# A gated graph layer on one core: the sigmoid of r and z in two parts, r's in PSUM

**Profile.** The page is one execution under the profiler, slowest core; times in us unless marked ns, Lnnn a source line. Parts: engine busy times, 40 slices in busy tenths (PEclk is TensorE's granted clock), DMA queues, the critical chain, the costliest instruction groups (busy, mean ns, idle before and its releaser), DMA issues.

```text
span 526.5 us, 10668 instructions
## 1 busy us (share of the span) xinstructions
PE 497.6 (95%) x2951; PEld 445.0 (85%) x2951; DVE 470.2 (89%) x1077; ACT 420.3 (80%) x791; POOL 384.9 (73%) x368
## 2 busy tenths in 40 slices
PE   8997789999999999999999999999999999999992
PEld 3785668988899988988989888998889889899892
DVE  4896689899998999899998999999998999988867
ACT  4857668888888888888888888888888888887772
POOL 2876657787788778877877777888778778876535
PEclk9998999999999999999999999999999999999997
DMA  8210203122221112222111212221112222101111
GB/s 300 89 52 18 63 6 104 44 71 70 72 71 51 50 40 70 70 70 70 54 59 37 59 70 70 70 69 51 47 43 70 70 70 70 50 23 39 41 41 60
DMA packets 20261, 33.42 MB, mean 63 GB/s; under 512 B 2256, under 2 KB 6992, under 8 KB 20240
## 3 DMA queue, kind: packets, MB, share of 16 engines
q1 hardware_dynamic: 19872, 32.38, 19.1%
q10 hardware_dynamic: 288, 0.52, 0.4%
q0 software_dynamic: 80, 0.26, 0.1%
HBM read 24.77 MB, written 8.39 MB: 63 GB/s over the span
## 4 chain that ended last, share of the span: by engine, by line
PE 44%; DVE 38%; issue 12%; ACT 2%; DMA 1%; DVEq 1%; POOL 1%; POOLq 0%; ACTq 0%
PE alpha L410 13%; PE y_bank L410 9%; PE p_bank L447 9%; PE beta L410 8%; DVE mix L1540 6%; DVE masks L1474 5%; PE gamma L410 4%; DVE shared L1506 3%; DVE shared L1545 3%; DVE out_rows L1462 2%; DVE mix L1493 2%; DVE shared L1518 2%; DVE mix L1480 2%; DVE stats L1485 1%; DVE shared L1499 1%
## 5 line engine op out<-in xcount | busy, mean ns | idle before, releaser
L447 PE MATMUL p_bank<-y_hi,masks 128*128 128x256 f32 x256 | 69.6, 294 | 11.4 <-DVE y_lo L1549 4.6
L1900 POOL TENSOR_TENSOR shared<-x_rows,shared 128x512 f32<-128x512 f32 x28 | 36.3, 1298 | 50.1 <-ACT shared L1060 50.1
L447 PEld LDWEIGHTS p_bank<-y_hi,masks 128*128 128x128 f32 x256 | 48.4, 189 | 21.8 <-DVE y_lo L1549 10.7
L447 PE MATMUL p_bank<-y_lo,masks 128*128 128x256 f32 x256 | 66.8, 283 | 0.0
L1892 POOL TENSOR_TENSOR x_lo<-x_f,x_hi 128x1024 fp32r<-128x1024 f32 x27 | 65.2, 2415 | 0.0
L1474 DVE TENSOR_SCALAR masks<-adj_in 128x256 fp32r<-128x256 int32 x108 | 51.2, 474 | 0.7 <-issue 0.2
L1895 POOL TENSOR_TENSOR y_lo<-shared,y_hi 128x512 fp32r<-128x512 f32 x28 | 40.6, 1451 | 14.6 <-ACT y_hi L1051 14.3
L447 PEld LDWEIGHTS p_bank<-y_lo,masks 128*128 128x128 f32 x256 | 48.6, 190 | 1.3
L410 PE MATMUL y_bank<-wd_hi,x_hi 128*128 128x512 f32 x112 | 47.2, 421 | 1.4 <-DVE wd_lo L1512 1.2
L1004 ACT ACTIVATE p_bank<-p_bank,ratio 128x256 f32<-128x256 f32 x112 | 44.8, 439 | 0.0
L410 PE MATMUL y_bank<-wd_lo,x_hi 128*128 128x512 f32 x112 | 44.6, 398 | 0.0
(11 more groups left out here) (315 smaller groups left out, 1787.1 us busy)
## 6 DMA issues: line engine op xcount, KB each, us to landing
x_f<-in_xT SPq DMA_DIRECT2D x32, 256.0 KB, 2.6
x_rows<-in_x SPq DMA_DIRECT2D x32, 256.0 KB, 2.7
out<-shared SPq DMA_DIRECT2D x31, 256.0 KB, 2.0
adj_in<-in_adjT SPq DMA_DIRECT2D x32, 128.0 KB, 2.0
shared<-in_wgT SPq DMA_DIRECT2D x2, 576.0 KB, 6.2
shared<-in_wdT ACTq DMA_DIRECT2D x2, 256.0 KB, 5.2
vec_rows<-in_vectors SPq DMA_DIRECT2D x1, 512.0 KB, 6.5
shared<-in_wgT SPq DMA_DIRECT2D x2, 192.0 KB, 6.9
```

The costliest lines, as they stand in the source:

```text
L447: last = nc.tensor.matmul(p_bank[:, b * H:(b + 1) * H], masks[:, k % 2, g, d, :], part[:, g, d * H:(d + 1) * H], start=first, stop=(part i ...
L1900: nc.gpsimd.tensor_tensor(from_n[:, :], x_rows[:, m % 2, :, :].rearrange("p g f -> p (g f)"), n_sb[:, :], ALU.subtract).then_inc(from_read ...
```

**Timings so far.**

| What | Value |
|---|---|
| Median of 3 runs | 527.69 us (527.12 to 528.52) |
| The profiled execution: time, span | 528.25 us, 526.5 us |
| Busy: TensorE, VectorE, ScalarE, GpSimd | 95%, 89%, 80%, 73% |
| Granted TensorE clock, mean | 0.991 |
| L1474 VectorE, one mask, mean of 108 | 474 ns |
| L1046 ScalarE, sigmoid of r and z, 128x1024, mean of 28 | 1,052 ns |
| L1060 ScalarE, tanh, 128x512 from SBUF to SBUF, mean of 28 | 629 ns |
| L1057 ScalarE, idle ahead of it until a product in alpha is done | 18.3 us |

**Computes.**

```python
mask = (adj[None] == labels[:, None, None, None])             # 4 labels
weight = mask / (sum(mask, -1) + EPS)
agg = einsum('dbmn,bnh->bmdh', weight, hid).reshape(B, N, D * H)
out = relu(agg @ Wd.T + bd)
r = sigmoid(out @ Wri.T + bri + hid @ Wrh.T + brh)
z = sigmoid(out @ Wzi.T + bzi + hid @ Wzh.T + bzh)
n = tanh(out @ Wni.T + bni + r * (hid @ Wnh.T + bnh))
out = (1 - z) * n + z * hid
return (out - mean) / sqrt(var + LN_EPS) * gamma + beta
```

**Modification.** The one sigmoid over r and z becomes two instructions. r's is written to the PSUM bank `mix`, under the new semaphore `r_ready`, as soon as C11 and C21 are there and the normalized rows of the pair before have left `mix` (`result_ready`). z's is written to `rz_sb` as before and no longer waits for `rn_ready`. VectorE's multiply then reads r in `mix` and the hidden term in SBUF, and writes `mix` in place. The mask of label 0 of the next pair, ahead of the counts' reciprocal before, stands behind the low part of C21. All of this is in `fast_step`; the first steps and the tail stay as they were.

```diff
@@ -237,6 +237,7 @@
         c12_ready = sem("c12_ready")
         c21_ready = sem("c21_ready")
         c22_ready = sem("c22_ready")
+        r_ready = sem("r_ready")
         rz_ready = sem("rz_ready")
         rn_ready = sem("rn_ready")
         pre_ready = sem("pre_ready")
@@ -1039,11 +1040,16 @@
                 if n >= 2:
                     act.wait_ge(yl22_ready, up(n - 1))
                 nc.scalar.activation(u3_y[:, :], y_alpha[:, :], ACT.Copy).then_inc(u3y_ready, 1)
-                for ready in (c11_ready, c21_ready, c22_ready, c12_ready):
-                    act.wait_ge(ready, up(m + 1))
+                act.wait_ge(c11_ready, up(m + 1))
+                act.wait_ge(c21_ready, up(m + 1))
+
+                act.wait_ge(result_ready, up(2 * m, 2))
+                nc.scalar.activation(mix[:, :].rearrange("p (g f) -> p g f", g=2), c_sb[:, :, 0, 128:GATE], ACT.Sigmoid)\
+                    .then_inc(r_ready, 1)
+                act.wait_ge(c22_ready, up(m + 1))
+                act.wait_ge(c12_ready, up(m + 1))
                 act.wait_ge(zpart_ready, up(m))
-                act.wait_ge(rn_ready, up(m))
-                nc.scalar.activation(rz_sb[:, :, :, :], c_sb[:, :, :, 128:GATE], ACT.Sigmoid).then_inc(rz_ready, 1)
+                nc.scalar.activation(rz_sb[:, :, 1, :], c_sb[:, :, 1, 128:GATE], ACT.Sigmoid).then_inc(rz_ready, 1)
                 act.wait_ge(p1_done, up(q + 1))
                 act.wait_ge(yl11_ready, up(n))
                 nc.scalar.activation(beta[:, :], alpha[:, :], ACT.Copy).then_inc(beta_seeded, 1)
@@ -1523,8 +1529,6 @@
                 dve.wait_ge(half_ready, up(2 * i - 2, 2))
                 nc.vector.tensor_scalar(counts[:, i % 2, :, :], t_bank[:, 0:2 * D].rearrange("p (g d) -> p g d", g=2),
                                         EPS, None, ALU.add).then_inc(counts_ready, 1)
-                if has_pair(i + 1):
-                    mask(i + 1, 0)
                 dve.wait_ge(counts_ready, up(i + 1))
                 dve.wait_ge(out_ready, up(2 * i - 2, 2))
                 nc.vector.reciprocal(rcount[:, i % 2, :, :], counts[:, i % 2, :, :]).then_inc(rcount_ready, 1)
@@ -1533,13 +1537,10 @@
                 nc.vector.scalar_tensor_tensor(ratio[:, i % 2, :, :],
                                                t_bank[:, 0:2 * D].rearrange("p (g d) -> p g d", g=2)[:, :, 1:4:2], EPS,
                                                rcount[:, i % 2, :, 0:4:2], ALU.add, ALU.mult).then_inc(ratio_ready, 1)
-                dve.wait_ge(rz_ready, up(m + 1))
-                dve.wait_ge(pre_ready, up(m))
-                dve.wait_ge(result_ready, up(2 * m, 2))
-
-                nc.vector.tensor_tensor(mix[:, :].rearrange("p (g j f) -> p g j f", g=2, j=2), c_sb[:, :, :, 0:128],
-                                        rz_sb[:, :, 0, :].rearrange("p g (j f) -> p g j f", j=2), ALU.mult)\
-                    .then_inc(rn_ready, 1)
+                dve.wait_ge(r_ready, up(n))
+                nc.vector.tensor_tensor(mix[:, :].rearrange("p (g j f) -> p g j f", g=2, j=2),
+                                        mix[:, :].rearrange("p (g j f) -> p g j f", g=2, j=2),
+                                        c_sb[:, :, :, 0:128], ALU.mult).then_inc(rn_ready, 1)
                 dve.wait_ge(rn_ready, up(m + 1))
                 dve.wait_ge(tanh_ready, up(m))
                 nc.vector.tensor_tensor(pre_n[:, :].rearrange("p (g j f) -> p g j f", g=2, j=2),
@@ -1548,6 +1549,8 @@
                 dve.wait_ge(yh21_ready, up(n))
                 nc.vector.tensor_tensor(*split_lo(y_lo[:, EVEN, half(0)], y_alpha[:, :], y_hi[:, EVEN, half(0)]))\
                     .then_inc(yl21_ready, 1)
+                if has_pair(i + 1):
+                    mask(i + 1, 0)
                 dve.wait_ge(yp3_done, up(n))
                 dve.wait_ge(u2y_ready, up(n))
                 nc.vector.tensor_tensor(u2_y[:, :], y_gamma[:, :], u2_y[:, :], ALU.add).then_inc(y12_ready, 1)
```

**After the run.** The kernel now needs 1.8% less time.

The median went from 527.85 us (526.93 to 528.56, 6 runs) to 518.02 us (517.66 to 518.81, 6 runs): a ratio of 0.9817, with a 95% interval of 0.9803 to 0.9832.

A forecast was written before the change was run, and what follows sets the result against it. In the steady steps TensorE was taken as nearly full, with one recurring wait for y_lo of C21. The sum was 527.7 - 9.5 (wait) + 0.8 (ScalarE) = about 519 us; predicted 518.8 us, range 515 to 524.

The forecast's parts named there:

- contention with GpSimd for SBUF: VectorE's multiply of r, 1,610 ns median against 699 at best: read as contention that a PSUM operand avoids, saving 0.7 to 0.9 us.
- The wait as the ceiling of the gain: TensorE's wait for y_lo of C21, about 0.50 us a step, 9.5 us over 19 steps; VectorE's remaining saving becomes idle time.
- The multiply at 0.69 us: VectorE's multiply with r in PSUM should take about 0.69 us, like the same-shaped add behind it at 692 ns.
- its 0.47 us: The mask on VectorE, 0.47 us, moves behind the subtraction for y_lo of C21, shortening the queue ahead of it.
- the sum, 1.2 us: Multiply and mask together bring y_lo of C21 some 1.2 us earlier, over twice TensorE's 0.5 us wait, which should vanish.
- ScalarE's second instruction: Two sigmoids of 512 instead of one of 1,024, plus r's waits for the normalized rows: 0.5 to 1 us charged in all.
- the 0.2 us that the prediction had: ScalarE's two sigmoids, about 2 x 0.63 against 1.05 us for one: 0.2 us more a step.
- the strongest counter-case: ScalarE stands at r's sigmoid, seeds come late, TensorE waits 0.6 us in 28 steps: about 535 us; slower had 0.06.

**Why the prediction was right.**

**The cause.** The prediction read the multiply's two lengths, 0.70 us at best and 1.61 in the median, as contention with GpSimd for SBUF, which an operand in PSUM avoids. That was right. VectorE's multiply of r read two operands in SBUF, and GpSimd's subtraction for y_lo of C22 (the low part of block C22), in SBUF too, fell on the same moment. The two don't run side by side: whichever starts second waits until nearly the end of the first. In 19 of 28 steps GpSimd was 0.06 to 0.37 us ahead; the multiply then took 1.50 to 1.80 us instead of 0.70, VectorE's next subtraction (y_lo, the low part, of C21) came late, and TensorE lost about 0.5 us at the aggregation products that need it. With r in PSUM the multiply takes 0.69 us in all steps, beside a GpSimd instruction that keeps its 1.30 us. Moving r to PSUM alone gave 518.78 us against 527.34; the same split with r left in SBUF gave 528.27; and the old multiply with GpSimd's subtraction cut to 8 columns gave 518.65. Operand and partner each remove the cost alone, so it is the collision of the two and not either one's own speed.

The Trainium skill, "SBUF — State Buffer", section "Who interferes with whom", says that a VectorE instruction with two SBUF inputs contends with a GpSimd instruction that reads SBUF, that the port the two engines share is an exclusive lock and the order of issue decides who blocks, and that with at most one SBUF input there is no contention (outside the modes in which VectorE uses two ports). The trace of the kernel before agrees in all 28 steps, and that of the kernel with the split alone as well: 1.79 against 1.31 us when GpSimd is 0.08 us ahead, 0.70 against 1.81 us when it is 0.05 us behind, and 0.69 beside 1.30 us with one operand in PSUM. One SBUF input isn't always enough, as the mask below shows; whether it ran in such a two-port mode no run here shows.

**The wait as the ceiling of the gain.** The prediction took TensorE's wait, 0.50 us in 19 steps or 9.5 us, and not VectorE's saving. That held: VectorE was busy for 23.7 us less, but the span fell by 10.3. Between the first and the last steady step it is 9.2 us for 18 waiting steps, 0.51 each, and 0.6 us more in the first step, which waited longest: 9.8 us for the wait in all. (Most of the remaining 0.5 us lies ahead of the first steady step, in code that is the same in both.) TensorE now runs its 14.86 us a step without a gap at this place. The rest of VectorE's saving shows mostly as VectorE waiting for ScalarE, ahead of the sums of the transposed blocks: 7.3 us in 9 steps before, and after the change (total us, times, longest us):

```profile
DVE o_sums L1562 <- ACT o_sums L1069: 20.2, 27, 1.1
```

**The multiply at 0.69 us.** The prediction read the new multiply's length from the add behind it, which had one operand in PSUM and took 692 ns each time. It came out at 690 ns. A neighbour with the same shape and the operand kinds that the change will use was the right row to price it by.

**The mask.** The change also moves one of VectorE's masks out of the way, from ahead of the multiply to behind y_lo of C21. The prediction added its 0.47 us to the multiply's saving and called the sum, 1.2 us, more than twice what was needed. That is so, and the mask's move wasn't needed at all: without it the kernel took 518.78 us, with it 518.02, with intervals that overlap. Moved alone, with everything else as before, it gave 521.73 us: the multiply then started ahead of GpSimd in 22 steps instead of 9, and was short in exactly these. The prediction didn't see that the order of two starts decides, though the shortest and the longest multiply, 699 and 1,799 ns, hinted at it.

Nor did it see that the mask collided too. It reads only one tile in SBUF, yet in its old place it took 0.44 to 0.57 us in 25 steps and ended 0.14 to 0.16 us after GpSimd's subtraction for x_lo in each of them; in its new place, with GpSimd idle, it takes 0.28 us in all 27. Before (start us, us):

```profile
304.90 2.42 POOL L1892 TENSOR_TENSOR x_lo<-x_f,x_hi 128x1024 fp32r<-128x1024 f32 x1
306.90 0.57 DVE L1474 TENSOR_SCALAR masks<-adj_in 128x256 fp32r<-128x256 int32 x1
```

After:

```profile
303.10 0.28 DVE L1480 TENSOR_SCALAR masks<-adj_in 128x256 fp32r<-128x256 int32 x1
```

This is why the race was so close. The held mask made the multiply start 0.40 to 0.41 us after the end of x_lo in these 25 steps, and GpSimd's y_lo of C22 started 0.04 to 0.49 us after the same end.

**ScalarE's second instruction.** The prediction charged 0.8 us for it, and this term was mis-sized: the runs show none of it in the end, and the time came out 0.8 us below the forecast of 518.8. The two sigmoids take 0.60 and 0.62 us where the one took 1.05, so 0.17 us more a step, close to the 0.2 us that the prediction had. But no wait of TensorE comes of it. Two kernels without the collision show as much: the one with two sigmoids and the mask unmoved took 518.78 us, and the one with the old single sigmoid and GpSimd's subtraction cut to 8 columns 518.65. r's sigmoid did stand for the normalized rows, as the strongest counter-case had it (ScalarE standing there, its seeds late, TensorE waiting for them, 535 us), but briefly. The waits of ScalarE after the change (total us, times, longest us):

```profile
ACT mix L1047 <- DVE shared L1512: 3.9, 13, 0.4
...
ACT shared L1063 <- PE alpha L411: 15.4, 28, 0.7
```

It waited 3.9 us in 13 steps, and its later wait for a product in `alpha` shrank from 18.3 to 15.4 us: the delay came mostly out of time in which ScalarE would have stood anyway.

**What to carry to other kernels.**

When one instruction has two lengths in a trace, set its start beside those of the other engine in the same memory, step by step: if the later starter is always the long one, the two exclude each other, and a change of order wins some of the races while another home for one operand ends them all. A result that ScalarE has to write anyway can go to a PSUM bank that is free at that time, and the VectorE instruction behind it then has only one operand in SBUF. Let the trace confirm it, since the mask collided with one. Price such a change by the wait of the engine that bounds the step, here 0.5 us, and not by the time that the freed engine saves.

**What the runs showed of the hardware.**

When VectorE and GpSimd collide, the record of the engine that waits begins when it would have started and contains the stand: no wait is listed for it, it is simply long. It ends about 0.15 us sooner than the end of the first plus its own length: the multiply that began 0.08 us after GpSimd's subtraction ended 0.56 us after it (307.73 + 1.79 against 307.65 + 1.31), although it takes 0.70 us alone. And small instructions stand as long: with GpSimd's subtraction cut to 8 columns, it took 0.21 us in the 17 steps in which it came first, often by 0.01 us or less, and 0.43 to 0.76 us in the 11 in which it came second; the group's row (busy us, mean ns) gives the mean of both kinds, 375 ns:

```profile
L1895 POOL TENSOR_TENSOR y_lo<-shared,y_hi 128x8 fp32r<-128x8 f32 x28 | 10.5, 375 | 15.8 <-ACT y_hi L1051 15.5
```

The collisions aren't all gone. VectorE's add of the mixed rows, which reads two SBUF operands, took 811 ns in the mean before and 957 ns after the whole change. It meets a GpSimd sum in nearly every step of both kernels, but the sum now starts first in 13 of 27 steps instead of 6, and in these the add takes 1.23 to 1.27 us instead of 0.69. No wait of TensorE is put down to it, so nothing here shows a cost:

```profile
L1486 DVE TENSOR_TENSOR mix<-shared 128x512 f32<-128x512 f32 x27 | 25.8, 957 | 0.0
```
